# Both expert offsets read at the head of a step, and the next rows transposed between the up and the down products

## The chip, the cores and the metric

The kernel runs on one core of a Trainium2 chip. TensorE (PE) multiplies and transposes, VectorE (DVE), ScalarE (ACT) and GpSimd (POOL) work on vectors, SyncE (SP) issues transfers. Each has its own instruction queue and they meet at semaphores. The metric is the device time of one execution in microseconds, here the median of several runs.

## The reference, cut to what matters

Four layers with residuals over 16 x 256 tokens of 128 channels: a gated recurrence, a linear layer, a second recurrence and, last, attention with 16 heads followed by a mixture of four experts with one expert for each token. Only this last part is touched:

```python
def _moe(x, ln_w, ln_b, router_w, expert_wv, expert_proj):
    h = _layernorm(x, ln_w, ln_b)
    expert_idx = jnp.argmax(h @ router_w, axis=-1)
    out = jnp.zeros_like(x)
    for e in range(4):
        gate_raw, value = jnp.split(h @ expert_wv[e], 2, axis=-1)      # 128 -> 512, 512
        y = gate_raw * jax.nn.sigmoid(gate_raw) * value @ expert_proj[e]   # 512 -> 128
        out = out + jnp.where((expert_idx == e)[..., None], y, 0.0)
    return out
```

## The kernel before, in words

The layers ahead of the mixture run stage by stage in chunks of 512 tokens, all in SBUF. For the mixture the kernel sorts tokens by expert. It does so in two groups of 16 tiles of 128 tokens: DVE works out a position for each token, and POOL scatters the rows (normalised row, residual and token number) into a DRAM array `sorted_rows`, in which each expert's rows are padded to whole blocks of 128. That gives 19 blocks for each group, 38 in all, and each block belongs to one expert. `exp_i` holds for each block the offset of its expert's weights, and PE reads it into a register with `value_load` (L1377).

The loop over the 38 blocks (k = 0 to 37) is a software pipeline of steps s. In step s PE works on three blocks:

- `block_turn` of block s (L1346 to L1349): once its rows have landed and ACT has taken the previous ones, PE transposes them into a PSUM bank. ACT then copies them out with scale and bias (L762, `hT`).
- `block_up` of block s - 1 (L1351 to L1356): waits for `hT`, and multiplies it by the expert's up weights, two products of 512 columns (four matmuls in the profile, L1355). ACT applies silu (L768), DVE multiplies by the value half (L1098, `glu`).
- `block_back` of block s - 3 (L1358 to L1364): four transposes of `glu` into a bank, which ACT copies out (L773, `gT`).
- `block_down` of block s - 3 (L1367 to L1371): waits for `gT`, and accumulates four products with the expert's down weights (eight instructions). DVE adds the residual (L1108), POOL scatters the block to the output (L586).

An offset is read for `block_up` and once more for `block_down`. Each read is a chain on PE's sequencer: a load from SBUF into a register, a register operation, a check of its bounds. The register then enters the address of every weight slice, which are register operations of their own (at L1355 and L1371), and these carry the waits of their part.

All engines run their parts in the order of their queue. ACT does in each step the copy of block s - 3 (L773), silu of block s - 1 (L768), the copy of block s (L762). DVE does glu of block s - 1, then the output of block s - 3. POOL puts, while the first group runs, one scatter of the second group's rows between two outputs (L560), and once every four blocks it adds up a residual (L568). SP loads each block's rows as soon as the output of the block eight earlier is made (L450), and the first rows of the second group only when all 16 scatters of that group have landed.

`run_steps` (L102) writes steps 0 to 7 and 32 to 40 out one by one, and runs steps 8 to 31 as a counted loop of three rounds with eight steps in each. In the counted loop the block number is a register, so the address of a read has to be worked out as well, and each round ends with a branch.

Of the kernel before, what the change touches and what calls it, by code (L numbers as in the profile page):

```python
# [101 lines left out]
def run_steps(eng, n, step, lag, period=2, peel=1, loop=True):  # L102

    lo = max((lag + period - 1) // period, peel) * period
    hi = lo + (n - lo) // period * period if loop else lo

    def fixed(s):
        step(s, lambda l: (s - l, (s - l) % period, (s - l) // period), lambda l: 0 <= s - l < n)  # L110

    for s in range(lo):
        fixed(s)
    if hi > lo:
        with eng.Fori(0, (hi - lo) // period) as i:
            for w in range(lo, lo + period):
                step(i * period + w,
                     lambda l: (i * period + (w - l), (w - l) % period, i + (w - l) // period),
                     lambda l: True)
    for s in range(hi, n + lag):  # L120
        fixed(s)
# [32 lines left out]
def model_kernel(nc, x_in, params_in, w_in, w_out, w_ffn, disha2, w_kvr, w_o, w_qk, w_v, w_proj,  # L154
# [9 lines left out]
    with ExitStack() as ctx:  # L164
# [293 lines left out]
        def _(pool):  # L458
# [80 lines left out]
            def cut_future(b, u, g):  # L539

                kb, _, nh = GROUPS[g]
                pool.wait_ge(s_exp.sem, s_exp.done(b, g + 1))
                part = Pt[:, (NG * u + g) % PTS, :].rearrange("p (h t) -> p h t", h=2 * nh)[:, :, 0:P]
                pool.affine_select(part, part, pattern=[[0, 2 * nh], [1, P]], compare_op=ALU.is_ge, fill=zero,  # L544
                                   base=0, channel_multiplier=-1).then_inc(s_cut.sem, 1)
# [569 lines left out]
        def _(pe):  # L1115
# [230 lines left out]
            def block_turn(k, u, turn_):  # L1346
                s_rows.wait_done(pe, u, turn_)
                pe.wait_ge(s_hT.sem, s_hT.done(k - 1))
                pe.transpose(ps[:, 0, 0:P], hs[:, u, :], ident[:]).then_inc(s_bT.sem, 1)  # L1349

            def block_up(k, u, turn_, e):  # L1351
                pe.wait_ge(s_hT.sem, s_hT.done(k))
                pe.wait_ge(s_glu.sem, s_glu.freed(k))
                for n in range(2):
                    ins = pe.matmul(ps[:, 1 + 2 * n + u % 2, :], hT[:, u % 2, :], W_up[:, ds(e * 2 + n * FF, FF)],  # L1355
                                    start=True, stop=True)  # L1356
                ins.then_inc(s_up.sem, 1)

            def block_back(k, u, turn_):

                pe.wait_ge(s_glu.sem, s_glu.done(k))
                pe.wait_ge(s_gTc.sem, s_gTc.done(k - 1))
                for f in range(FB):
                    ins = pe.transpose(ps[:, 5, f * P:(f + 1) * P], glu[:, u % 2, f * P:(f + 1) * P], ident[:])  # L1364
                ins.then_inc(s_gT.sem, 1)

            def block_down(k, u, turn_, e):  # L1367
                pe.wait_ge(s_gTc.sem, s_gTc.done(k))
                pe.wait_ge(s_yc.sem, s_yc.freed(k))
                for f in range(FB):  # L1370
                    ins = pe.matmul(ps[:, 6 + u % 2, 0:C], gT[:, u % 2, f * P:(f + 1) * P],  # L1371
                                    W_down[:, ds(e + f * C, C)], start=(f == 0), stop=(f == FB - 1))
                ins.then_inc(s_dn.sem, 1)

            def blocks(s, at, live):
                def expert(l):
                    return pe.value_load(exp_i[0:1, ds(at(l)[0], 1)], min_val=0, max_val=(E - 1) * FF)  # L1377

                if isinstance(s, int) and s == 3:
                    pe.wait_ge(route_v, ROUTED[-1] + E)  # L1380
                if live(3):
                    block_back(*at(3))
                if live(1):
                    block_up(*at(1), expert(1))
                if live(3):
                    block_down(*at(3), expert(3))
                if live(0):
                    block_turn(*at(0))

            run_steps(pe, NB, blocks, 3, ROWS)  # L1390


# [52 lines left out]
```

## Time and profile before

| | us |
|---|---|
| Median of 3 runs | 680.68 |
| Lowest and highest run | 678.34, 683.28 |
| The profiled execution | 684.84 |
| Its span, first to last instruction | 683.1 |
| PE busy in the span | 534.4 (78%) |
| DVE, ACT, POOL busy | 407.8, 323.8, 280.7 |
| Mean granted TensorE clock | 0.862 |
| The mixture's block loop | about 528 to 675 |

A profile lists for every instruction the engine, the line and the time. PE is TensorE's matmuls, PEld its weight loads, PEldq, ACTq and the like the sequencer's own operations (waits, register work) of an engine; these don't count as busy. Matmul ends are modelled, and neighbouring matmuls overlap in the record: the distance of their starts tells more than their lengths. "issue" is idle time for which the profile shows no releaser.

### The profile page before, as it was taken

The numbers are of one execution on the slowest core, as the hardware profiler recorded it, in microseconds if no ns is written. First come the engines' busy times: TensorE is split into PE (matmuls) and PEld (weight loads), VectorE is DVE, ScalarE is ACT, GpSimd is POOL, SyncE is SP. The second block draws the span as 40 slices with busy tenths as digits, with TensorE's granted clock in tenths as the row PEclk, the third lists the DMA queues.
The fourth block names the chain that finished last, engine by engine and source line by source line (L and its number), as shares of the span: only waits on it lengthen the run. The fifth ranks groups of instructions, "written<-read, shape, count | busy, mean of one in ns | idle before, by whom it ended". The sixth has DMA issues, their size and how long they took to land.

```text
span 683.1 us, 12608 instructions
## 1 busy us (share of the span) xinstructions
PE 534.4 (78%) x3786; PEld 309.6 (45%) x3787; DVE 407.8 (60%) x1087; ACT 323.8 (47%) x553; POOL 280.7 (41%) x320
## 2 busy tenths in 40 slices
PE   0767576856477789999999999977826999999994
PEld 0433463423243332444444444436825465656653
DVE  4257689899587777777778777713673222222221
ACT  1859475723155530655656556671302344434441
POOL 0335512743178860344443444452045166622222
PEclk9879776988777765999999999995555799999998
DMA  7000150000014554212222122013013133121100
GB/s 217 1 0 1 52 243 1 0 1 1 0 47 109 137 144 120 50 50 84 62 60 81 48 82 59 2 50 136 1 48 119 47 90 93 58 75 50 57 23 10
DMA packets 35656, 42.82 MB, mean 63 GB/s; under 512 B 6799, under 2 KB 29970, under 8 KB 34848
## 3 DMA queue, kind: packets, MB, share of 16 engines
q1 hardware_dynamic: 30272, 34.40, 17.5%
q0 software_dynamic: 2752, 6.32, 2.7%
q10 hardware_dynamic: 2592, 1.61, 0.9%
q8 instruction: 20, 0.33, 0.2%
q14 instruction: 20, 0.16, 0.1%
HBM read 24.44 MB, written 17.99 MB: 62 GB/s over the span
## 4 chain that ended last, share of the span: by engine, by line
PE 47%; issue 17%; DVE 14%; POOL 9%; ACT 5%; SPq 4%; DVEq 2%; DMA 2%; POOLq 0%; ACTq 0%
PE ps L1355 11%; PE ps L1261 7%; PE ps L1209 5%; PE ps L1371 5%; PE ps L1143 4%; POOL XN L519 3%; PE ps L1229 3%; PE ps L1272 3%; ACT stack_k L762 2%; SPq L386 2%; PE ps L1325 2%; DVE mix L927 2%; POOL rv L501 2%; PE ps L1217 2%; SPq L407 2%
## 5 line engine op out<-in xcount | busy, mean ns | idle before, releaser
L995 DVE TENSOR_REDUCE M<-ps 128x2 f32<-128x512 f32 (+1 forms) x192 | 125.6, 684 | 39.1 <-PE ps L1209 37.3
L730 ACT ACTIVATE Pt<-ps 128x1024 f32<-128x1024 f32 x96 | 98.0, 1025 | 71.0 <-PE ps L1217 70.3
L544 POOL TENSOR_SCALAR_AFFINE_SELECT Pt<-Pt 128x512 f32<-128x512 f32 (+1 forms) x96 | 75.5, 787 | 124.4 <-ACT Pt L730 124.3
L1098 DVE TENSOR_TENSOR gv<-tr,ps 128x512 f32<-128x512 f32 x38 | 26.1, 688 | 105.7 <-ACT tr L768 105.7
L1355 PE MATMUL ps<-stack_q,stack_k 128*128 x152 | 78.8, 642 | 10.4 <-ACT stack_k L762 10.4
L1209 PE MATMUL ps<-stack_k,stack_q 48*128 48x256 bf16 (+1 forms) x512 | 80.1, 260 | 0.0
L586 POOL DMA_INDIRECT out<-stack_k x38 | 37.5, 987 | 86.0 <-DVE stack_k L1108 85.1
L1217 PE MATMUL ps<-stack_q,stack_k 50*128 50x128 bf16 (+1 forms) x512 | 71.0, 248 | 0.0
L1261 PE MATMUL ps<-Pt,Vx 128*32 128x128 f32 (+1 forms) x1024 | 61.5, 334 | 5.0 <-ACT xs L721 4.0
L1178 PE MATMUL ps<-ga,W_qk 128*128 128x512 f32 x64 | 41.9, 816 | 21.6 <-DVE mix L964 17.5
L768 ACT ACTIVATE tr<-ps 128x512 f32<-128x512 f32 x38 | 22.7, 597 | 63.1 <-PE ps L1355 63.1
L1130 PE MATMUL ps<-ident,xs 128*128 128x128 f32 x128 | 23.4, 314 | 32.3 <-ACT xs L662 17.6
L1371 PEld LDWEIGHTS ps<-W_down,ga 128*128 128x128 f32 x304 | 39.7, 191 | 19.2 <-issue 19.2
L1209 PEld LDWEIGHTS ps<-stack_k,stack_q 48*128 48x128 bf16 x512 | 29.6, 97 | 36.9 <-issue 15.2
L560 POOL DMA_INDIRECT sorted_rows<-XN,stack_k x32 | 31.3, 977 | 32.8 <-DVE stack_k L1087 23.5
L1355 PEld LDWEIGHTS ps<-stack_q,stack_k 128*128 128x128 f32 x152 | 26.7, 196 | 39.4 <-issue 39.4
L1371 PE MATMUL ps<-W_down,ga 128*128 x304 | 40.3, 275 | 1.5 <-ACT ga L773 1.5
L1168 PE MATMUL ps<-mix,W_kvr 128*128 128x512 f32 x48 | 30.5, 787 | 11.9 <-DVE mix L927 11.9
L1229 PE MATMUL ps<-masks_b,ident_b 128*128 128x256 bf16 x128 | 37.9, 296 | 0.2 <-DVE M L995 0.2
L519 POOL TENSOR_SCALAR XN<-X,rp,mr 128x128 f32<-128x128 f32 x32 | 25.1, 791 | 29.2 <-ACT xs L662 29.2
L1130 PEld LDWEIGHTS ps<-ident,xs 128*128 128x128 f32 x128 | 17.9, 164 | 39.9 <-issue 31.4
L1178 PEld LDWEIGHTS ps<-ga,W_qk 128*128 128x128 f32 x64 | 16.3, 268 | 42.0 <-DVE ga L955 22.9
(153 smaller groups left out, 1020.4 us busy)
## 6 DMA issues: line engine op xcount, KB each, us to landing
qk_parts<-Pt SPq DMA_DIRECT2D x64, 96.0 KB, 2.2
stack_k<-sorted_rows SPq DMA_DIRECT2D x38, 128.5 KB, 2.2
stack_q<-qk_parts SPq DMA_DIRECT2D x32, 96.0 KB
stack_k<-qk_parts SPq DMA_DIRECT2D x32, 96.0 KB
sorted_rows<-stack_q SPq DMA_DIRECT2D x2, 1285.0 KB, 9.6
sorted_rows<-stack_q SPq DMA_DIRECT2D x2, 1156.5 KB, 7.2
X<-in_x SPq DMA_DIRECT2D x8, 256.0 KB, 7.7
stack_q<-qk_parts SPq DMA_DIRECT2D x32, 64.0 KB
```

The source lines that it names most:

```text
L519: ins = pool.tensor_scalar(XRES[:, n, :], X[:, n, :], f[:, n:n + 1], mr[:, n:n + 1], ALU.mult, ALU.add)
L544: pool.affine_select(part, part, pattern=[[0, 2 * nh], [1, P]], compare_op=ALU.is_ge, fill=zero, base=0, channel_multiplier=-1).then_inc(s ...
L730: nc.scalar.activation(Pt[:, (NG * u + g) % PTS, :].rearrange("p (k n) -> p k n", k=2), ps[:, 2 + 2 * (g % 2):4 + 2 * (g % 2), :], ACT.Exp ...
L995: dve.tensor_reduce(to, src, AX_X, ALU.max).then_inc(s_max.sem, 1)
L1130: ins = pe.transpose(ps[:, 0, j * P:(j + 1) * P], src, ident[:])
L1178: pe.matmul(ps[:, 1 + n, :], W_qk[:, n * C:(n + 1) * C], hc[:, u, :], start=True, stop=True).then_inc(s_mmD.sem, 1)
L1209: return pe.matmul(bank[:, k * w:(k + 1) * w], QS[rows, lane, pair, q], KS[rows, lane, pair, 0:w], start=False, stop=True, skip_group_chec ...
L1217: return pe.matmul(ps[:, 2 + 2 * (g % 2) + r, k * w:(k + 1) * w], KS[rows, lane, first[r] + k, kb * P:(kb + 1) * P], QS[rows, lane, first[ ...
L1229: pe.matmul(bank.rearrange("p (h k c) -> p h k c", h=2, k=2)[:, :, 1, :], ident_b[:], masks_b[:, 0:2, :], start=True, stop=False, skip_gro ...
L1261: ins = pe.matmul(ps[32 * j:32 * j + 32, 6, r * T + kb * P:(r + 1) * T], Vx[:, u, kb, HP * r + pair, :], Pt[:, (NG * u + g) % PTS, r * 512 ...
L1355: ins = pe.matmul(ps[:, 1 + 2 * n + u % 2, :], hT[:, u % 2, :], W_up[:, ds(e * 2 + n * FF, FF)], start=True, stop=True)
L1371: ins = pe.matmul(ps[:, 6 + u % 2, 0:C], gT[:, u % 2, f * P:(f + 1) * P], W_down[:, ds(e + f * C, C)], start=(f == 0), stop=(f == FB - 1))
```

## The change

PE reads both offsets at the very start of a step, ahead of `block_back`. The turn of the next block is issued after the up product and ahead of the down product, where it had been the last part of a step. Nothing else is altered, on PE or elsewhere.

```diff
                 if isinstance(s, int) and s == 3:
                     pe.wait_ge(route_v, ROUTED[-1] + E)
+                e1, e3 = (expert(l) if live(l) else None for l in (1, 3))
                 if live(3):
                     block_back(*at(3))
                 if live(1):
-                    block_up(*at(1), expert(1))
-                if live(3):
-                    block_down(*at(3), expert(3))
+                    block_up(*at(1), e1)
                 if live(0):
                     block_turn(*at(0))
+                if live(3):
+                    block_down(*at(3), e3)
```

## Rows read from the trace of the kernel before

**Rows 1.** Chain of waits, 500 us to the end: its shares by line

```profile
by line: PE ps L1355 40.7%; PE ps L1371 17.2%; ACT stack_k L762 9.1%; issue 6.5%; PE ps L1325 4.0%; PE ps L1349 2.6%; PE ps L1318 2.1%; DMA sorted_rows<-XN,stack_k 1.4%; DMA stack_k<-sorted_rows 1.1%; DVE bn L790 0.7%; DVE V L869 0.7%; POOL
```

**Rows 2.** The same chain in order of time: start, length, what

```profile
538.82 1.98 PE ps L1355 x4
...
589.99 1.99 PE ps L1355 x4
...
598.33 2.06 DMA stack_k<-sorted_rows
...
601.63 1.98 PE ps L1355 x4
...
667.41 1.98 PE ps L1355 x4
```

**Rows 3.** Timeline of one step: start, length, engine, line, operation, idle before

```profile
645.49 1.98 PE L1355 MATMUL ps<-stack_q,stack_k 128*128 x4 [0.20 <-ACT stack_k L762]
...
647.30 1.05 PE L1371 MATMUL ps<-W_down,ga 128*128 x8
...
647.50 0.60 ACT L768 ACTIVATE tr<-ps 128x512 f32<-128x512 f32 x1 [1.52 <-PE ps L1355]
...
648.19 0.27 PE L1349 MATMUL ps<-ident,stack_k 128*128 128x128 f32 x1
...
648.30 0.60 PE L1364 MATMUL ps<-ident,gv 128*128 128x128 f32 x4
648.58 0.46 ACT L762 ACTIVATE stack_k<-ps,params 128x128 f32<-128x128 f32 x1 [0.48 <-PE ps L1349]
...
649.18 0.69 PE L1355 MATMUL ps<-stack_q,stack_k 128*128 x1 [0.28 <-ACT stack_k L762]
```

**Rows 4.** By source line, that step, then all reads: ns min/median/max, first and last start

```profile
L1355 PE MATMUL ps<-stack_q,stack_k x4: 592/592/692, 645.5 to 646.9; 128*128 x4
L1355 PEldq FUSED_REGOPS  x3: 46/46/46, 645.4 to 649.1; - x3
...
L1377 PEldq TENSOR_LOAD <-stack_k x2: 297/302/306, 645.6 to 647.2; - x2
...
L1371 PEldq FUSED_REGOPS  x4: 42/46/46, 646.4 to 646.8; - x4
...
L1353 PEldq EVENT_SEMAPHORE  x1: 51/51/51, 647.8 to 647.8; - x1
...
L1377 PEldq TENSOR_LOAD <-stack_k x76: 297/302/500, 527.9 to 672.0; - x76
```

**Rows 5.** Timeline of the tail, 672 to 674 us

```profile
672.47 0.60 PE L1364 MATMUL ps<-ident,gv 128*128 128x128 f32 x4
...
673.82 0.97 PEld L1371 LDWEIGHTS ps<-W_down,ga 128*128 128x128 f32 x8 [0.99 <-issue]
```

**Rows 6.** By source line, in the counted loop: one step, then the end of a round

```profile
L1377 PEldq FUSED_REGOPS  x3: 46/151/151, 572.2 to 573.8; - x3
...
L115 PEldq COMPARE_BRANCH  x1: 219/219/219, 584.5 to 584.5; - x1
...
L1362 PEldq ALU_OP  x1: 36/36/36, 584.9 to 584.9; - x1
```

**Rows 7.** By source line, at the change of group, 598.6 to 600.5 us

```profile
L1348 PEldq EVENT_SEMAPHORE  x1: 51/51/51, 598.7 to 598.7; - x1
...
L1362 PEldq EVENT_SEMAPHORE  x1: 51/51/51, 600.4 to 600.4; - x1
```

**Rows 8.** Busy time by stretch: us, then PE, PEld, DVE, ACT, POOL, granted clock, DMA

```profile
551.00:561.00 10.00, 9.24 (x50) 6.26 (x49) 2.84 (x9) 4.69 (x9) 6.73 (x7) 1.00 0.32 91
...
457.00:462.90 5.90, 3.31 (x48) 1.62 (x43) 1.23 (x6) 2.41 (x4) 1.93 (x3) 1.00 0.79 272
463.50:469.00 5.50, 4.15 (x18) 3.57 (x18) 1.56 (x5) 1.17 (x2) 1.27 (x1) 0.50 0.55 232
530.00:538.00 8.00, 7.09 (x12) 2.82 (x11) 0.69 (x1) 1.31 (x4) 0.59 (x1) 0.50 0.12 40
```

## The prediction

> **What bounds the kernel now.** I first asked which stretch the change can touch: in the chain of waits from 500 us to the end, the loop's up products hold 40.7% and its down products 17.2% [rows 1]. So the loop over 38 blocks is itself the path. The chain's up products give its pace [rows 2]: 14 intervals from 538.82 to 589.99 and 18 from 601.63 to 667.41, both 3.655 us in the mean. Only around the change of group, 589.99 to 601.63, do three of them take 11.64. In each step the timeline [rows 3] shows the link that the change goes for: the turn at 648.19, ACT's copy at 648.58, the next up product at 649.18 after 0.28 of idle time released by that copy. Beside it PE has only the transposes of the back part.
>
> What would remain if that link vanished? By starts [rows 3]: up to down 1.81 (645.49 to 647.30), less 0.10 because a first matmul out of idle lasts 692 ns and the others 592 [rows 4], 1.71; down to turn 0.89; turn to back 0.11; four transposes 0.44. That is 3.15 of array work in 3.655. The 0.5 that stands idle would be 16 us over 32 intervals. The question is what else closes near 3.15.
>
> **PE's sequencer.** The lines of PE's own queue in one step [rows 4] show an order of work beside the array's. The wait for the copied rows (L1355) passes at 645.4. The first expert read starts at 645.6, and with its checks and one more wait it lasts until L1371 at 646.4, 0.7 without that wait. L1371's four address operations run from 646.4 to 646.8. The second read starts at 647.2 and L1353 stands at 647.8, 0.6. Then the queue waits until 649.1. So it needs 2.4 of 3.7 us, and both reads, 0.65 each in the mean, lie beside the array's up product. They cost nothing only because the sequencer runs ahead.
>
> **The change, part by part.** Nothing is added or removed: 38 turns, 76 reads, the same matmuls, no DMA. In steps 0 to 2 the order comes out as before, so nothing changes until the up product at 538.82.
>
> (a) The turn goes ahead of down, so ACT's copy has down (0.89) and back (0.44) beside it. But ACT must finish silu first. The chain through ACT becomes: up to silu 2.01 less the 0.10 of an idle start, 1.91 (645.49 to 647.50); silu 0.60; 0.05 to the copy (an estimate, since 0.03 to 0.1 lie between other operations that follow each other); copy and start of the next up 0.60 (648.58 to 649.18) [rows 3]. Together 3.16, no shorter than the array's 3.15.
>
> (b) Both reads go to the head. They now stand between the down part and the next step's back part, and a loop closes that was open before: L1371's wait for ACT's copy of the gated block, four address operations, two reads, back, ACT's copy, L1371's wait. That the wait holds everything is seen at the tail, where down's weights start only at 673.82, after that copy [rows 5]. The loop's length: address operations 0.5 with the step to the next (646.4 to 646.9); two reads 2 x 0.65 = 1.3 [rows 4]; 0.1 from a passed wait to the first weights (645.4 to 645.49); from the first transpose at 672.47 to down's weights, 1.35, less that 0.1, plus 0.05 for a start out of idle (between nothing and the 0.10 of the up product), 1.30. Sum 3.20. I add 0.05, since reads have a median of 302 ns but reach 500 [rows 4]: 3.25. This loop, no bound before, is now the longest of the three.
>
> (c) In the counted loop (steps 8 to 31) L1377 has three register operations for two reads, one of them a short address operation ahead of a read [rows 6]. It costs 0.1 a step, and in a quarter of the steps I allow for two of them: 3.38. The branch and its bookkeeping, 584.5 to 584.9 [rows 6], stand in the new loop as well: 0.45 twice, and 0.35 for entry and exit together, 1.25 in all.
>
> (d) The change of group. Block 19's rows land at 600.39 (598.33 + 2.06) [rows 2]. They come from a scatter behind block 14's output, which DVE makes after the glu of block 16. None of that moves relative to up(16) at 589.99, so the landing stays 10.4 behind it, while PE gets to its wait about 1.9 us ahead of it. PE now waits in the turn with down(16) and back(17) behind. From the landing: down's waits and addresses 0.6, the loop's address operation and two reads 1.4, 0.1 to the weights, four transposes out of idle 0.5. The next up starts at +2.6, where it now starts at +1.24 (601.63). Loss 1.35, and the three intervals there gain nothing else.
>
> (e) The tail. The last back part waits behind a read that lay beside ACT's copy: 0.5 + 0.65 + 0.1 = 1.25 after L1371's wait, where it now comes after down's 0.89 and 0.1: 0.25, once. On the other queues: POOL has 6.73 of 10 us busy in the first group [rows 8], 2.5 a step, which still fits in 3.38. SP loads the rows of a block once the block eight before it is out, five steps ahead of need.
>
> **The sum.** 11 intervals outside the counted loop x (3.655 - 3.25) = 4.45; 21 inside x (3.655 - 3.38) = 5.8; minus 1.25, 1.35 and 0.25: 7.4 us less. The profiled execution took 684.84 with its span of 683.1 and would take 677.4; against the median of the runs, 680.68, that is 673.3. The least certain terms are (b), where 0.1 either way makes 3.2 us, and (c), where a second address operation in every step would cost 1.6.
>
> One rule of the Trainium skill speaks to (d). The row first: L1348 ran at 598.7, and the sequencer's next operation, L1362, only at 600.4, with the landing [rows 7]; the waiting turn held the sequencer for 1.7 us. The Trainium skill, Perfetto Trace Analysis, Tensor Engine Instruction, has it that such an instruction waits in a queue of its own and that the sequencer is by then ready for the next. The trace does not agree, and I go by the row.
>
> **The rivals.** *The array bounds (0.15).* If the two reads overlap in part, the step is 3.16: 32 x 0.495 = 15.8, less 0.3 at the group change, 665.2; up to 669 if it is partly so. For it: 0.1 is all that separates the chains. Against: in the queue each read has its own operations behind it, and they come 0.65 apart.
>
> *The clock falls at the group change (0.2).* PE idles 1.9 us there, works 1, idles 1. In 457 to 462.9 it was busy 3.31 of 5.90 and the next stretch has 0.50 granted, 1.2 GHz [rows 8]. Against: the wait of today, shorter, leaves it at 1.00, 2.4 GHz. Some 8 us or more of dense work at 0.50 lie at the loop's start (530 to 538, busy 7.09 of 8). At half clock 9 us do 4.5 us of work: gain 7.4 - 4.5 = 2.9, 677.8.
>
> *The waiting turn does not hold the sequencer (0.05).* Then down's part and the reads pass during the wait, and after the landing come 0.11, 0.89 and 0.44: +1.5 instead of +2.6. Gain 8.5, 672.2. It is what the rule above would do.
>
> *Slower (0.07).* Two reads in a row may take longer than two apart. At 0.50 each, the longest seen, a step is 3.65 outside and 3.78 inside the loop, and with the 2.85 of (c), (d) and (e) that makes 5 us more, 686. The fixed losses eat the gain from a mean step of 3.57 on; from 3.78 on it is slower by 1%.
>
> **How the numbers follow.** My forecast has 0.53, and some three fifths of it lie beyond 1% (6.8 us; 1% is about what a measurement of this kernel can tell from no change). Faster: 0.32 + 0.15 + 0.03 = 0.50. Within 1%: the clock's 0.2 and the rest of the forecast, 0.43. Slower 0.07. The range goes from 666, most of the array's case, to 680.5, past the clock's; it leaves out the slower case and the edge of the first. The likeliest case alone is 670 to 677.
>
> **What would show it.** Up products 3.2 to 3.3 apart outside the counted loop and 3.35 to 3.5 in it; the up product no longer released by ACT's copy; PE idle by 0.1 to 0.2 ahead of the back part (L1364), with nothing but issue as its releaser; two reads 0.65 apart. The landing still 10.4 after up(16), the next up 2.6 later. Intervals of 3.16 with no gap before L1364 mean the array's case; 3.6 and a gap of 0.4 mean that the reads cost more; 0.50 granted after 600 means the clock. I am wrong at the root if L1371's wait does not precede the reads in the queue.

## The result, and the profile after

| | before | changed |
|---|---|---|
| Median of 20 runs each | 680.59 | 677.7 |
| Lowest and highest | 676.56, 685.24 | 671.31, 681.28 |
| Ratio, with its 95% interval | | 0.9943 (0.9918 to 0.9968) |
| Span of the profiled execution | 683.1 | 676.0 |
| First matmul of the first up product to the last of the last | 529.0 to 668.8, 139.8 | 526.5 to 661.5, 135.0 |

The kernel is faster by 0.57%. The ratio goes by the means (681.02 and 677.17), so it is 3.9 us; the medians differ by 2.9. The forecast was 7.4. The two profiled spans differ by 7.1, but 2.5 of that lies ahead of the first up product, where both kernels are the same. So the loop's own length is the better measure. It lost 4.7 us (138.4 to 133.7 between the first matmuls of the first and the last up product), and that fits the ratio (its interval is 2.2 to 5.6 us).

The intervals between up products, by the starts of their first matmuls (us, the interval that ends in step 2 first; steps 8 to 31 are the counted loop, 8, 16 and 24 its rounds' first steps, and step 20 is the one after the change of group):

```
before    4.90 4.90 3.62 3.69 3.62 3.70 | 3.62 3.69 3.62 3.70 3.62 3.69 3.61 3.70 | 3.62 3.69 3.61 3.70 4.32 3.69 3.62 3.70
          | 3.61 3.69 3.61 3.70 3.62 3.69 3.61 3.70 | 3.62 3.69 3.62 3.70 3.61 3.69 3.61
changed   4.90 4.90 3.25 3.29 3.25 3.33 | 3.85 3.80 3.48 3.44 3.37 3.53 3.50 3.53 | 4.10 3.68 3.43 3.39 6.15 3.39 3.36 3.41
          | 4.00 3.74 3.39 3.39 3.36 3.39 3.36 3.40 | 3.60 3.39 3.24 3.29 3.25 3.33 3.25
```

One step of the changed kernel outside the counted loop, in the timeline (start, length, engine, line, operation; compare [rows 3]):

```profile
643.84 1.88 PE L1355 MATMUL ps<-stack_q,stack_k 128*128 x4
...
645.56 0.27 PE L1349 MATMUL ps<-ident,stack_k 128*128 128x128 f32 x1
...
645.67 1.06 PE L1371 MATMUL ps<-W_down,ga 128*128 x8
645.76 0.60 ACT L768 ACTIVATE tr<-ps 128x512 f32<-128x512 f32 x1 [1.06 <-PE ps L1355]
646.25 0.45 ACT L762 ACTIVATE stack_k<-ps,params 128x128 f32<-128x128 f32 x1
...
646.62 0.63 PE L1364 MATMUL ps<-ident,gv 128*128 128x128 f32 x4
...
647.08 0.59 PE L1355 MATMUL ps<-stack_q,stack_k 128*128 x1
```

The link of the kernel before is gone: the turn (645.56) now precedes down, ACT's copy (646.25) runs beside down, and the up product at 647.08 follows the back part without an idle time. What is new stands ahead of the back part. Down starts at 645.67 and needs 0.89, but L1364 starts 0.95 later. The queue says why. L1369 in it is down's other wait (its PSUM bank is free again), and L1371 the wait for ACT's copy of the gated block. By line, the same step (ns min/median/max, first and last start; compare [rows 4]):

```profile
L1369 PEldq EVENT_SEMAPHORE  x1: 51/51/51, 643.9 to 643.9; - x1
...
L1371 PEldq FUSED_REGOPS  x4: 42/46/46, 644.7 to 645.1; - x4
...
L1377 PEldq TENSOR_LOAD <-stack_k x2: 296/297/298, 645.2 to 645.9; - x2
...
L1362 PEldq EVENT_SEMAPHORE  x1: 51/51/51, 646.5 to 646.5; - x1
```

The sequencer is through with L1369 at 643.9 and then stands 0.8 us until ACT's copy lets L1371 pass at 644.7. Four address operations follow, then two reads 0.64 apart (645.23 and 645.87), and the back part's wait only at 646.5. The first transpose is 0.1 behind it. Over all of L1355 the idle time that ACT's copy ended, 10.4 us in 38 waits before, has gone; first the kernel before, then the changed one:

```profile
L1355 PE MATMUL ps<-stack_q,stack_k x152: 592/592/1217, 529.0 to 668.8; 128*128 x152
...
  ACT stack_k L762: 10.4, 38
...
L1355 PE MATMUL ps<-stack_q,stack_k x152: 592/592/1217, 526.5 to 661.5; 128*128 x152
...
  ACT stack_k L762: 1.8, 3
```

### The profile page after: what moved, and what is told of

Read it like the earlier page. It is cut to its first block, busy times and chain, and to the rows that moved or that the text cites. A ratio compares the mean times of both kernels' runs of the same rounds, so it can differ in the third digit from the quotient of the medians.

```text
span 676.0 us, 12608 instructions
## 1 busy us (share of the span) xinstructions
PE 525.8 (78%) x3786; PEld 298.8 (44%) x3787; DVE 408.1 (60%) x1087; ACT 320.4 (47%) x553; POOL 280.7 (42%) x320
## 4 chain that ended last, share of the span: by engine, by line
PE 48%; issue 16%; DVE 14%; POOL 9%; SPq 4%; ACT 3%; DMA 2%; DVEq 2%; POOLq 0%; ACTq 0%
PE ps L1355 10%; PE ps L1261 7%; PE ps L1209 6%; PE ps L1371 4%; POOL XN L519 3%; PE ps L1229 3%; PE ps L1364 3%; PE ps L1143 3%; PE ps L1272 3%; SPq L386 2%; PE ps L1217 2%; POOL rv L501 2%; PE ps L1226 2%; SPq L407 2%; PE ps L1325 2%
## 5 line engine op out<-in xcount | busy, mean ns | idle before, releaser
L1209 PE MATMUL ps<-stack_k,stack_q 48*128 48x256 bf16 (+1 forms) x512 | 82.1, 265 | 0.0
L1355 PE MATMUL ps<-stack_q,stack_k 128*128 x152 | 75.4, 620 | 1.8 <-ACT stack_k L762 1.8
L1217 PE MATMUL ps<-stack_q,stack_k 50*128 50x128 bf16 (+1 forms) x512 | 73.2, 254 | 0.0
L1261 PE MATMUL ps<-Pt,Vx 128*32 128x128 f32 (+1 forms) x1024 | 63.3, 342 | 4.9 <-ACT xs L721 4.0
L1371 PEld LDWEIGHTS ps<-W_down,ga 128*128 128x128 f32 x304 | 37.0, 192 | 12.3 <-issue 12.3
L1371 PE MATMUL ps<-W_down,ga 128*128 x304 | 40.4, 276 | 1.5 <-ACT ga L773 1.5
L773 ACT COPY ga<-ps 128x512 f32<-128x512 f32 x38 | 22.2, 585 | 34.2 <-PE ps L1364 34.1
L1355 PEld LDWEIGHTS ps<-stack_q,stack_k 128*128 128x128 f32 x152 | 26.9, 197 | 22.7 <-issue 22.7
```

What stands on the lines that cost most here:

```text
L1209: return pe.matmul(bank[:, k * w:(k + 1) * w], QS[rows, lane, pair, q], KS[rows, lane, pair, 0:w], start=False, stop=True, skip_group_chec ...
L1217: return pe.matmul(ps[:, 2 + 2 * (g % 2) + r, k * w:(k + 1) * w], KS[rows, lane, first[r] + k, kb * P:(kb + 1) * P], QS[rows, lane, first[ ...
L1261: ins = pe.matmul(ps[32 * j:32 * j + 32, 6, r * T + kb * P:(r + 1) * T], Vx[:, u, kb, HP * r + pair, :], Pt[:, (NG * u + g) % PTS, r * 512 ...
```

## The experiments

Loop length below is from the first matmul of the first up product to the last matmul of the last one (line L1355, 152 matmuls, first and last start of each profile). It leaves out the scatter of the part ahead of the loop.

| kernel | loop length | median | ratio to before (95%) |
|---|---|---|---|
| before | 139.8 | | |
| changed | 135.0 | 677.7 | 0.9943 (0.9918 to 0.9968) |
| the turn alone | 125.6 | 667.87 | 0.9825 (0.9767 to 0.9882) |
| the reads alone | 141.0 | 683.71 | 1.0024 (0.9982 to 1.0065) |
| changed, a third read | 156.0 | 696.07 (one run) | |
| before, an extra read | 141.4 | 679.67 (one run) | |
| changed, one read | 124.9 | 666.63 (one run) | |
| changed, steps written out | 127.7 | 670.84 | 0.9869 (0.9825 to 0.9913) |
| changed, early scatters | 132.2 | 672.37 | 0.9877 (0.9842 to 0.9912) |
| turn, split reads, early scatters | 121.8 | 663.65 | 0.9787 (0.9733 to 0.9841) |
| the same, written out | 121.7 | 663.78 | 0.9729 (0.9677 to 0.9782) |
| the same with the loop, ACT's order swapped | 121.3 | 663.17 (one run) | |

### The turn alone

```diff
                 if live(1):
                     block_up(*at(1), expert(1))
-                if live(3):
-                    block_down(*at(3), expert(3))
                 if live(0):
                     block_turn(*at(0))
+                if live(3):
+                    block_down(*at(3), expert(3))
```

> One part alone: the turn goes ahead of down, and each read stays where the kernel before had it (the up read behind back, the down read ahead of down's wait). My theory: in the changed kernel the step is held by a loop of PE's sequencer (L1371's wait, four address operations, two reads, back, ACT's copy). With the reads out of it that loop is about 1.9 us long and no bound, and what is left is the chain through ACT, 3.16 us, or 3.26 if each up product starts from idle. Intervals between up products 3.15 to 3.27 in and outside the counted loop, no longer interval at the rounds' ends; the interval over the change of group still near 6.1; the whole about 12 to 14 us below the kernel before (ratio 0.980 to 0.984). The rival, that ACT's chain or the array itself sets the 3.27 to 3.5 of the changed kernel, expects intervals as in the changed kernel and a ratio of about 0.994.

The intervals are 3.16 in and outside the counted loop, with single ones of 3.19 to 3.25, and 6.68 over the change of group, where about 6.1 was expected. PE comes to that wait earlier than in the changed kernel; the three intervals there sum to 13.00, beside 12.97. The round ends hardly show (3.24 and 3.25 at one of them). The timeline of PE in one step:

```profile
624.84 1.88 PE L1355 MATMUL ps<-stack_q,stack_k 128*128 x4
626.55 0.27 PE L1349 MATMUL ps<-ident,stack_k 128*128 128x128 f32 x1
626.66 1.06 PE L1371 MATMUL ps<-W_down,ga 128*128 x8
627.56 0.60 PE L1364 MATMUL ps<-ident,gv 128*128 128x128 f32 x4
627.99 1.02 PE L1355 MATMUL ps<-stack_q,stack_k 128*128 x2
```

Each part starts as the one ahead of it lets go: 1.71, 0.11, 0.90, 0.43. This is the 3.15 that the prediction worked out as array work. So one part of the change by itself gives 1.75%, and adding the other takes two thirds of it away. It is 13.8 us below the kernel before by the median and 14.2 by the loop, at the upper end of what was expected.

### The reads alone

```diff
+                e1, e3 = (expert(l) if live(l) else None for l in (1, 3))
                 if live(3):
                     block_back(*at(3))
                 if live(1):
-                    block_up(*at(1), expert(1))
+                    block_up(*at(1), e1)
                 if live(3):
-                    block_down(*at(3), expert(3))
+                    block_down(*at(3), e3)
```

> The other part alone: both reads at the head, the turn last as before. My theory: the link turn, ACT's copy, up closes again at 3.62 and 3.69 us, and the reads' loop (3.4 in the counted loop) is shorter and stays hidden, so usual intervals are as before, 3.66. It shows only where that slack is gone: 0.4 to 0.7 us longer at each of the counted loop's entry and two round ends, and about 0.9 at the change of group. Whole +2 to +4 us, ratio 1.003 to 1.006. The rival, that the reads at the head are what gives the gain, expects a ratio below 1.

Usual intervals are 3.62 and 3.70, as expected. At the starts of rounds two come as 3.76 and 3.97, or 3.73 and 3.92, and over the change of group 5.00 instead of 4.32. The chain of waits there (start, length, what):

```profile
599.06 1.98 DMA stack_k<-sorted_rows
601.09 0.33 PE ps L1349
601.42 1.16 issue
602.58 0.63 PE ps L1364 x4
603.21 1.72 PE ps L1355 x4
```

The 1.16 us of "issue" between the landed turn and the back part are the two reads with nothing beside them. The ratio cannot tell 0.24% from none, but the loop in this one profile is 1.2 longer (the expected 2 to 4 was too much). The reads at the head bring nothing of themselves; where the slack ends they cost.

### One read more, in both kernels

The extra read's result is not used. In the changed kernel it stands behind the two reads, in the kernel before ahead of the up product's read:

```diff
                 e1, e3 = (expert(l) if live(l) else None for l in (1, 3))
+                if live(1):
+                    expert(1)
                 if live(3):
                     block_back(*at(3))
```

```diff
                 if live(3):
                     block_back(*at(3))
+                if live(1):
+                    expert(1)
                 if live(1):
                     block_up(*at(1), expert(1))
```

> The changed kernel with a third read at the head (its value unused), in steps that have an up product. My theory: it stands in the loop that bounds the step, so every interval from the fourth up product on grows by a read, 0.65 us: 3.9 outside and 4.0 to 4.15 in the counted loop, about 22 us in all. A theory by which the array or ACT bounds the step, and the sequencer has slack, expects less than 0.3 us a step.

> The kernel before with an extra read (its value unused) ahead of the up product's own read. My theory: the sequencer needs 2.4 of 3.66 us, with the extra read 3.05, so usual intervals stay at 3.62 and 3.69; only the interval over the change of group, where the reads come after the landing, grows by 0.65. Whole under +2 us. If a read costs its 0.65 us wherever it stands, +24 us.

In the changed kernel the usual interval rose to 3.91 to 4.05 outside the counted loop and 4.00 to 4.32 in it, 4.33 to 4.65 in the rounds' first two steps, 21 us in all. Over the change of group it fell from 6.15 to 5.59, since PE comes to the wait later. In the kernel before it stayed at 3.62 and 3.70; the change of group went from 4.32 to 5.16, two round starts to 3.96 and 3.87. By line, first the changed kernel with its 114 reads, then the kernel before with the extra read:

```profile
L1355 PE MATMUL ps<-stack_q,stack_k x152: 592/592/1218, 523.8 to 679.8; 128*128 x152
...
L1377 PEldq TENSOR_LOAD <-stack_k x114: 294/299/547, 522.0 to 682.9; - x114
```

```profile
L1355 PE MATMUL ps<-stack_q,stack_k x152: 592/593/1217, 522.1 to 663.5; 128*128 x152
```

The same read costs 0.6 to 0.7 us a step in one place and 0.04, in the mean, in the other. Each is one run, but the two differ by far more than runs do. This is the sharpest evidence that the sequencer, idle for a third of each step before, stands in the loop that bounds the step after.

### One read instead of two

```diff
-                e1, e3 = (expert(l) if live(l) else None for l in (1, 3))
+                e1 = expert(1) if live(1) else None
+                e3 = None if not live(3) else e1 if live(1) else expert(3)
```

> The changed kernel with one read in a step's head instead of two: the down product takes the register that was read for the up product, two blocks on, so blocks at a change of expert are multiplied by the wrong down weights; the work is the same in size. My theory: the reads' loop becomes 2.6 to 2.8 us and no longer bounds, so intervals fall to ACT's chain, 3.16 to 3.2, inside and outside the counted loop; over the change of group 5.5 instead of 6.15. The rival, that it is the place of the turn or something else in the new order that holds 3.27 to 3.5, expects them unchanged.

This kernel leaves out the down product's own offset and is a control of time alone. Intervals are 3.16 in the whole loop from the fourth on, with 3.36 and 3.24 at two round starts and 6.01 over the change of group. The last was expected at 5.5: PE now reaches the wait earlier still, so more of the same landing shows (two steps of 3.16 and 6.01 sum to 12.33, against 12.97). The step's own part was right. Together with the third read this brackets the changed kernel: one read 3.16, two 3.27, three 3.96. From two to three it is the whole read, from one to two only what rises above the array's 3.16.

### The steps written out

```diff
-            run_steps(pe, NB, blocks, 3, ROWS)
+            run_steps(pe, NB, blocks, 3, ROWS, loop=False)
```

> The changed kernel with PE's 41 steps all written out, so without address operations for the reads, branches and their bookkeeping. My theory: all intervals are 3.25 to 3.33 as they are now outside the counted loop, the one over the change of group about 6.0, in all 5 us below the changed kernel, ratio to the kernel before about 0.987. The rival, that code of PE has to be fetched when it is written out, expects single intervals longer by a microsecond or more and a gain under 2 us over the changed kernel.

From the third on the intervals are 3.24 to 3.35, with two of 3.41 and 3.46, and no round end shows. The one over the change of group is 6.99, where about 6.0 was expected. The ratio came as forecast. Of the 7.3 us that the loop is shorter than the changed kernel's, 2.2 are luck, since the clock rose during the first two steps here (4.51 and 3.11 instead of 4.90 twice, at a granted clock of 0.68 and 1.00 instead of 0.50 and 0.54); 5 are the counted loop's. Here alone did the granted clock fall at the change of group, from 1.00 to 0.50 (2.4 to 1.2 GHz), after a stretch in which PE was busy 1.24 of 3.41; it was back at 1.00 in the stretch behind. Busy time by stretch (us; PE, PEld, DVE, ACT, POOL; granted clock; DMA):

```profile
586.25:589.66 3.41, 1.24 (x4) 0.22 (x2) 0.75 (x2) 0.79 (x2) 0.99 (x1) 1.00 0.51 147
589.66:593.07 3.41, 3.41 (x14) 3.21 (x15) 0.29 (x1) 0.64 (x2) 0.01 (x1) 0.50 0.36 104
593.07:600.00 6.93, 6.93 (x36) 4.56 (x35) 1.89 (x6) 3.34 (x7) 1.96 (x2) 1.00 0.16 44
```

Its change of group took 13.5 over three intervals, where the changed kernel has 13.0. PE sat idle for 2.2 us ahead of the turn here, and for 2.4 with the turn alone, where the granted clock held at 1.00: no run shows what decides it.

### Early scatters

```diff
             for k in range(NB):
-                if k < GT:
-                    if k % TPC == 0:
-                        add_streams((GT + k) // TPC)
-                    scatter(1, GT + k)
+                for j in range(k + TPC - 1 if k else 0, min(k + TPC, GT)):
+                    if j % TPC == 0:
+                        add_streams((GT + j) // TPC)
+                    scatter(1, GT + j)
```

> The changed kernel, and POOL does four of the second group's scatters before the first block's output instead of one, and stays four ahead, so the last is issued three blocks earlier. My theory: the landing of the second group's first rows is then no longer late, and the interval over the change of group falls from 6.15 to 3.4: 2.7 us less than the changed kernel, ratio to the kernel before about 0.990. If it were the reads behind the waiting turn and not the landing, it would stay above 5.

The interval went from 6.15 to 3.36, and the round ends stayed (4.15 and 3.72, 4.00 and 3.75). The loop is 2.8 shorter. So the landing was what PE waited for, and the order of work behind the wait costs only while the landing is late.

### The best version, and two controls

The turn ahead of down, the down read just ahead of the turn, the up read where it was, early scatters:

```diff
                 if live(1):
                     block_up(*at(1), expert(1))
-                if live(3):
-                    block_down(*at(3), expert(3))
+                e3 = expert(3) if live(3) else None
                 if live(0):
                     block_turn(*at(0))
+                if live(3):
+                    block_down(*at(3), e3)
```

> The turn ahead of down, the down read just ahead of the turn, the up read behind back as in the kernel before, and POOL's scatters four ahead. My theory: intervals of 3.16 everywhere, also over the change of group (3.16 to 3.3 where the turn alone had 6.68), so 3.4 us less than the turn alone; ratio to the kernel before 0.976 to 0.979, about 664 us.

The intervals are 3.16 from the fourth to the last, with one of 3.25 and one of 3.18, and the change of group is not to be seen. In the chain of waits from 570 to 592 us only PE is left:

```profile
by line: PE ps L1355 57.1%; PE ps L1371 28.4%; PE ps L1364 13.9%; PE ps L1349 3.5%
...
585.18 1.72 PE ps L1355 x4
586.90 0.11 PE ps L1349
587.01 0.89 PE ps L1371 x8
587.91 0.44 PE ps L1364 x4
588.34 1.72 PE ps L1355 x4
```

> The kernel with the turn ahead of down, separate reads and early scatters, PE's steps all written out. The control to the written-out changed kernel: here the reads and their address operations lie beside the array's work, so writing the steps out should bring nothing: intervals 3.16 as in the counted loop, ratio to the kernel before 0.976 to 0.980, apart from where the clock happens to rise in the first two steps. If the counted loop costs time by itself, it is 2 us or more faster than with the loop.

Written out, it has 3.16 in every interval from the fourth on, and its median is 663.78 beside 663.65. Against the changed kernel, where the same edit gave 5 us, it gives nothing: here a loop's bookkeeping was paid only where it stood in the chain that bounds. The ratios of the two, 0.9787 and 0.9729, come from different sets of runs of the kernel before, and their intervals overlap.

In the last control ACT copies the turned rows ahead of silu:

```diff
-            in_turn(act, NB, [(3, block_turned), (1, block_silu), (0, block_in_)])
+            in_turn(act, NB, [(3, block_turned), (0, block_in_), (1, block_silu)])
```

> The same kernel with the counted loop, and ACT copies the turned rows ahead of silu. Two chains stand at 3.16 and 3.15 us, ACT's (up, silu, copy, up) and the array's own work. If ACT's is what is left, taking silu out of it brings the array's 3.15 and no more, 0.01 us a step; up products are then released by nothing but issue and the array has no gap. If the array's figure is wrong and ACT alone bounds the step, intervals fall below 3.1. Silu and glu get later by 0.5, which nobody waits for.

ACT's order in the timeline is as meant, and the intervals remain 3.16. That its loop is 0.5 shorter comes from the first two steps (4.62 and 4.63 instead of 4.90 twice):

```profile
572.06 0.46 ACT L762 ACTIVATE stack_k<-ps,params 128x128 f32<-128x128 f32 x1 [1.25 <-PE ps L1349]
572.41 0.59 ACT L768 ACTIVATE tr<-ps 128x512 f32<-128x512 f32 x1
```

So the array alone sets the step. ACT's chain, worked out at the same length, was not what held it.

## Why the prediction was right, and where its size was off

**The mechanism held, step by step.** (a) The link turn, copy, up vanished from the array's timeline. ACT's chain, put at 3.16, was too long, though nothing hung on it: I had let the copy start 0.65 behind silu, and it starts 0.49 behind it (645.76 and 646.25), so that the chain is 1.92 + 0.49 + 0.60, about 3.0 by this estimate. (b) The loop through L1371's wait and the two reads took its place: forecast 3.25 outside the counted loop, measured 3.29 as the mean of ten. The two reads stand 0.64 apart, where the slots of [rows 4] gave 0.65. Against the forecast 4.45 for the part outside the counted loop, 3.7 came; half of the 0.7 that is missing lies in the first step behind the counted loop, 3.60.

**(c) was the term that was mis-sized.** Inside, the forecast was 5.8 minus 1.25 for the loop's ends, 4.55; the 21 intervals brought 2.3. A quarter of what is missing, 0.6, is in plain steps: the later ones take 3.36 to 3.41, near the forecast 3.38, but steps 10 to 15 take 3.37 to 3.53. In two of them one read took 434 or 437 ns, in a third 0.15 more passed between a register operation and the check behind it. Single long reads also stand in steps 8 and 9 (424 and 423 ns) and behind the counted loop's end (412 and 413). These six make some 0.7 of all that is missing, and their cause is open: POOL's scatters of the second group run beside the first four, but not beside the last two. Three quarters of what is missing inside, 1.6, are in the rounds' first two steps. The chain at one (start, length, what):

```profile
577.26 0.18 issue
577.45 0.63 PE ps L1364 x4
...
581.15 0.36 issue
581.52 0.65 PE ps L1364 x4
582.17 1.72 PE ps L1355 x4
584.00 0.89 PE ps L1371 x8
584.89 0.34 issue
585.23 0.63 PE ps L1364 x4
```

and by line in that step:

```profile
L1377 PEldq FUSED_REGOPS  x3: 46/151/151, 580.2 to 581.0; - x3
...
L115 PEldq COMPARE_BRANCH  x1: 219/219/219, 579.4 to 579.4; - x1
...
L1362 PEldq ALU_OP  x1: 32/32/32, 581.4 to 581.4; - x1
```

For a round's end I had counted the branch and what follows it, 0.45 (584.5 to 584.9 in [rows 6]), and a second address operation in a quarter of all steps. The branch makes 0.4 in this step and the second address 0.1. But with both reads there, the head also has, between the second read and the back part, the register work for two semaphore waits (L1361, L1362). It makes 0.2, and I had put it at nothing. The step after it has such work at two waits and a second address once more, 0.3. Over 3.38 a step the pairs at the three starts cost 0.9, 1.0 and 1.0: 2.9 where the forecast had 1.25 for all of the loop's ends, its exit included. Written out, these went, as they should.

**(d) was right.** The landing stayed 10.4 us behind up(16) (585.69 by its start; 593.98 plus 2.08 for the transfer). At the change of group the chain reads:

```profile
593.98 2.08 DMA stack_k<-sorted_rows
596.11 0.33 PE ps L1349
596.43 1.02 PE ps L1371 x8
597.46 0.74 issue
598.20 0.63 PE ps L1364 x4
598.83 1.72 PE ps L1355 x4
```

The next up product's first matmul came at 598.66, 2.60 after the landing, as forecast, and the three intervals sum to 12.97 against 11.64: 1.33 lost for 1.35. The sequencer was held by the waiting turn again, longer than in [rows 7]:

```profile
L1348 PEldq EVENT_SEMAPHORE  x1: 51/51/51, 592.5 to 592.5; - x1
...
L1369 PEldq EVENT_SEMAPHORE  x1: 51/51/51, 596.1 to 596.1; - x1
```

So the rule of the Trainium skill (Perfetto Trace Analysis, Tensor Engine Instruction) that such a wait leaves the sequencer free does not agree with this trace either: 3.6 us between two operations that stand 0.13 apart in other steps. (e) The tail, from the last up product's first matmul to the end of the span, lost about 0.1 (15.7 to 15.8), not 0.25.

**The rivals.** The array's case fell for this change but is the state of the kernel once the reads are apart: 3.16. The clock stayed at 1.00 through the changed kernel's wait (592.51 to 598.66), and through the longer one of the turn alone (586.44 to 593.12); it fell once, in the written-out kernel, for one row. The price put on it, 4.5 us, was too high: that kernel took some 0.5 more there. Slower reads in a row were seen singly, not as a rule.

**The chances.** The result lies within 1%, a case that had 0.43, and inside the range. It came there by the forecast's own case with a loop end that cost more, and not by the clock, to which half of that 0.43 had gone. The gain beyond 1%, which had 0.50, did not come, and the median, 677.7, lies just outside the 670 to 677 of the likeliest case: the mechanism was right, and only about half of the size.

## What to carry to other kernels

An engine's sequencer has a schedule of its own. Before moving a register read, look at what lies on both sides of it in the queue: a read that stands behind a wait, and ahead of the work from which that wait's next signal comes, lies in a loop, and its whole length counts (0.6 to 0.7 us here). A read between two parts that are issued ahead of the array cost 0.04. When two edits come together, time them apart: here one gave 1.75%, and the other took most of it back.

## What the hardware showed that I had not expected

Reads of a register from SBUF varied. In the changed kernel their mean was 322 ns while the first group runs and 309 while the second does, with six of 412 to 437; in the kernel before it was 307 and 304, and none but the very first, 500 ns, took more than 358. Kernels with the reads apart had single long ones too (454 with the turn alone, 469 in the best version written out), so two reads in a row are not the whole reason. The part ahead of the loop, whose PE instructions are the same in all of these kernels, ended between 522.1 and 529.4 us. That is more than most effects measured here, so a profile's stretch says more about an edit than its span.
